# Conv-attention hybrid on 8 cores: expert shares of three images summed by a VectorE reduction in place of GpSimd's tree

### What is the reference?

```python
x = x + conv3x3(group_norm(x)) + bias                    # layer 0, 32 images of 128 channels x 32 x 32
t = tokens(x)                                            # 1024 tokens x 128 channels an image
t = t + attention_and_small_ffn(layer_norm(t))           # 16 heads of 8, softmax over 1024 tokens
# the last part: 8 experts, the best 2 of each token weighed
n = layer_norm(t)
router_probs = softmax(n @ router_w + router_b)
top_p, top_i = top_k(router_probs, 2); top_p = top_p / sum(top_p)
expert_out = einsum('bnd,edc->bnec', n, expert_w) + expert_b
t = t + einsum('bnk,bnkc->bnc', top_p, take_along_axis(expert_out, top_i[..., None], axis=2))
```

### What was edited?

For the blocks that GpSimd added (`mix`), VectorE now adds the shares itself, right behind the gating of the block's second half: one `tensor_reduce` over the 8 shares of each channel into a new tile `shares_sum`, read with a stride of 128 elements, and one `tensor_tensor` that adds it to `x2`. Between them, and ahead of the first, VectorE waits for its own instruction before. `mix` and its calls leave GpSimd's stream; what waits for `mixed_ready` (VectorE's turn of the image, and its gating two blocks on) is as before.

```diff
+        shares_sum = sb("shares_sum", [128, C])
...
-            def mix(at, stages, base, where, blk):
-
-                tiles = of(at)
-                wait_taken(pool, base, where, "expert_bias", blk // 4, 0)
-                wait_taken(pool, base, where, "expert", blk, 1)
-                pair = tiles.gated[:, blk % 2, :, :]
-                link(nc.gpsimd.tensor_tensor(pair[:, 0, :], pair[:, 0, :], pair[:, 1, :], ALU.add))
-                link(nc.gpsimd.tensor_tensor(pair[:, 0, 0:256], pair[:, 0, 0:256], pair[:, 0, 256:512], ALU.add))
-                link(nc.gpsimd.tensor_tensor(pair[:, 0, 0:128], pair[:, 0, 0:128], pair[:, 0, 128:256], ALU.add))
-                nc.gpsimd.tensor_tensor(tiles.x2[:, blk, :], tiles.x2[:, blk, :], pair[:, 0, 0:128],
-                                        ALU.add).then_inc(mixed_ready, 1)
...
-                if "finish" in stages:
-                    mix(finish, stages, base, where, 0)
...
                     taken(last)
+                    if j == 1:
+                        dve.wait_ge(job_taken, base + (number + 1))
+                        link(nc.vector.tensor_reduce(shares_sum[:], tiles.gated[:, i % 2, :, :]
+                                                     .rearrange("p j (a c) -> p c (j a)", a=4), axis=AX.X, op=ALU.add))
+                        nc.vector.tensor_tensor(tiles.x2[:, i, :], tiles.x2[:, i, :], shares_sum[:],
+                                                ALU.add).then_inc(mixed_ready, 1)
```

More of the change, by code:

```diff
@@ L1554, in step_program @@
                     layer_rstd(1, step, 0)
-                if "finish" in stages:
-                    mix(finish, stages, base, where, 1)
                 if "half0" in stages:
@@ L1561, in step_program @@
                     layer_rstd(0, conv, 1)
-                if "finish" in stages:
-                    mix(finish, stages, base, where, 2)
-                    mix(finish, stages, base, where, 3)
                 if "attend" in stages and "second" not in stages and "half0" not in stages:
                     layer_rstd(1, step, 0)
-                if "finish" in stages:
-                    mix(finish, stages, base, where, 4)
-                    mix(finish, stages, base, where, 5)
                 if "pre" in stages:
                     image_rstd(pre)
[L1572 to L1575, removed]
                 pool.sem_clear(pool_step)
```

### What did one profiled run look like?

How to read it: one execution, slowest core, us unless ns; L and a number is a source line. 1 busy time by engine, 2 the same in 40 slices (tenths; PEclk the granted TensorE clock), 3 DMA queues, 4 the chain that set the end, 5 groups by cost and what they waited for, 6 DMA issues and landing times.

```text
span 577.9 us, 15073 instructions; the slowest of 8 cores (576.4 to 577.9 us)
## 1 busy us (share of the span) xinstructions
PE 536.4 (93%) x6336; PEld 186.1 (32%) x6343; DVE 411.6 (71%) x1122; ACT 507.7 (88%) x604; POOL 165.8 (29%) x222
## 2 busy tenths in 40 slices
PE   8998997999889999999998998999989889999997
PEld 3432221322222333223222432233214322422575
DVE  5786948968886977767657886655655678487776
ACT  2159999999999998999999999999998899799652
POOL 5110102034035101026765002047720102454130
PEclk9999999999999999999999999999999999999999
DMA  4510010004320000032322000231330000000021
GB/s 113 125 36 2 2 37 1 1 7 143 113 75 1 1 3 1 13 81 80 84 75 40 2 2 3 42 107 38 113 70 2 3 1 1 2 1 2 7 40 40
DMA packets 28676, 21.82 MB, mean 38 GB/s; under 512 B 18928, under 2 KB 21176, under 8 KB 28608
## 3 DMA queue, kind: packets, MB, share of 16 engines
q1 hardware_dynamic: 27600, 20.34, 13.0%
q10 hardware_dynamic: 1008, 0.51, 0.4%
HBM read 11.34 MB, written 8.39 MB: 34 GB/s over the span
## 4 chain that ended last, share of the span: by engine, by line
PE 46%; ACT 42%; DVE 10%; issue 1%; POOL 1%; DVEq 0%; POOLq 0%
ACT probs L1319 41%; PE sums_acc L908 17%; PE bank L921 8%; PE scores L887 7%; PE bank L800 6%; PE scores L921 3%; PE scores L781 2%; PE scores L800 1%; PE sums_acc L921 1%; DVE block_stats L1712 1%; DVE hidden L2075 0%; DVE values L1907 0%; ACT keys_queries L1335 0%; DVE sums L1978 0%; ACT hidden L1335 0%
## 5 line engine op out<-in xcount | busy, mean ns | idle before, releaser
L1319 ACT ACTIVATE probs<-scores 128x1024 f32<-128x1024 f32 x512 | 478.7, 1071 | 22.1 <-PE scores L887 20.3
L908 PE MATMUL sums_acc<-probs,values 128*32 128x512 f32 x2048 | 266.9, 603 | 1.6 <-DVE sums L1978 1.2
L887 PE MATMUL scores<-keys_queries 32*128 32x512 f16 x1024 | 101.2, 384 | 27.5 <-ACT probs L1319 25.5
L887 PEld LDWEIGHTS scores<-keys_queries 32*128 32x128 f16 x1024 | 26.1, 91 | 155.7 <-ACT probs L1319 129.9
L908 PEld LDWEIGHTS sums_acc<-probs,values 128*32 128x32 f32 x2048 | 43.3, 108 | 71.2 <-issue 61.0
L1456 POOL TENSOR_TENSOR variance<-token_stats,eps 128x4 f32<-128x4 f32 (+1 forms) x33 | 6.9, 210 | 197.6 <-DVE token_stats L1715 189.8
L1487 POOL TENSOR_TENSOR hidden<-hidden 128x512 f32<-128x512 f32 x22 | 28.2, 1283 | 73.3 <-DVE x L2071 54.4
L2075 DVE TENSOR_TENSOR hidden<-bank,gates_unscaled 128x512 f32<-128x512 f32 x44 | 30.3, 689 | 23.2 <-PE bank L921 21.4
L800 PE MATMUL bank<-padded,w_conv 128*128 128x512 f16 x162 | 39.9, 384 | 0.0
L921 PE MATMUL bank<-w_expert,normed 128*32 128x512 f16 x540 | 37.4, 379 | 0.3 <-DVE hidden L2075 0.3
L1458 POOL TENSOR_TENSOR rstd<-variance,minus_half 128x4 f32<-128x4 f32 (+1 forms) x33 | 32.1, 972 | 2.6
(11 more groups left out here) (371 smaller groups left out, 638.1 us busy)
## 6 DMA issues: line engine op xcount, KB each, us to landing
key_rows<-turned SPq DMA_DIRECT2D x12, 256.0 KB
query_rows<-turned SPq DMA_DIRECT2D x12, 256.0 KB
keys_queries<-key_rows SPq DMA_DIRECT2D x12, 256.0 KB
keys_queries<-query_rows SPq DMA_DIRECT2D x12, 256.0 KB
image<-in_x SPq DMA_DIRECT2D x3, 512.0 KB, 4.0
out_image<-image_out SPq DMA_DIRECT2D x32, 32.0 KB, 2.0
sums<-in_conv_w SPq DMA_DIRECT2D x1, 576.0 KB, 5.9
image<-in_x SPq DMA_DIRECT2D x2, 256.0 KB, 3.8
```

Source lines behind the costliest of these rows:

```text
L887: last = nc.tensor.matmul(scores[pair % 3][:, head % 2 * HALF:(head % 2 + 1) * HALF], keys[rows, quad, 128 * blk:128 * (blk + 1)], queries ...
L908: last = nc.tensor.matmul(sums_acc[STRIP * head:STRIP * (head + 1), :], values[:, blk, 8 * (quad // 2) + 2 * head + quad % 2, :], probs[:, ...
L1319: nc.scalar.activation(probs[:, at % RING, :], scores[at % 3][:, :], ACT.Exp, scale=SCORE_SCALE).then_inc(probs_ready, 1)
```

### How long did it take before?

| what | before |
|---|---|
| measured time, median of 3 | 580.53 us (580.31 to 580.66) |
| the profiled execution, time / span | 579.79 us / 577.9 us |
| TensorE (PE) busy | 536.4 us, 93% |
| ScalarE (ACT) busy | 507.7 us, 88% |
| VectorE (DVE) busy | 411.6 us, 71% |
| GpSimd (POOL) busy | 165.8 us, 29% |
| granted TensorE clock, mean of each core | 0.999 to 1.000 |
| chain of waits that ended last | PE 46%, ACT 42%, DVE 10%, POOL 1% |

### What did the forecast say?

TensorE and ScalarE were taken as nearly full, with VectorE acting by freeing the bank. Losses of 2 us (first image), 1 (second), 3 and 2 (last step) made 8, less 2 for relief: net +6 us, 586.5 us, range 581.5 to 592.

### Did it help?

Run time went up by 4.2%.

The changed kernel took 604.43 us (median; 602.87 to 604.55) beside 580.43 us for the kernel before: a ratio of 1.0415, 95% interval 1.0401 to 1.0428. That is 24 us more. The prediction was 586.5 us with a range up to 592, so the time lies far outside it.

What follows compares the result with a forecast made beforehand.

Steps and rivals of the forecast that it cites:

- The kernel is bound by TensorE and ScalarE together: Where the change acts, both nearly full, 9.5 to 10.0 and 9.3 to 10.0 of 10 us; VectorE's takes release expert jobs.
- GpSimd's tree was off the path: GpSimd's tree is almost never waited for; VectorE lost 1.1 us to it, so what leaves GpSimd is off the path.
- The direction, slower: Whole kernel: chance 0.83 of slower, 0.1 of within 0.2%, 0.07 of faster by over 0.2%.
- the way that was named for the other side: VectorE's relief equals the added work where it matters, TensorE's slack of about 0.4 us a group absorbs the rest: 579.5 us.
- The price of the reduction: VectorE's reduction of 1024 elements takes 1.22 us; with the sum (0.35) and two waits about 1.7 us a block.
- The sum by idle time: Dense stretches: added 1.7 us a block set against VectorE's idle time; first image, 0.5 short over some four blocks, 2 us.
- The second image: Its dense stretch: VectorE idle 1.8 us of 4, about even with the added work; 1 us for bad moments.
- The last step: VectorE idle 2.15 us of 15, three blocks bring 5.1: 3 us, and 2 more for two dense blocks ahead.
- The two blocks ahead of them: Two dense blocks ahead of the last step's three: 2 us more.
- Relief from GpSimd's absence: Some 2 us come back, as GpSimd's work no longer stretches VectorE's; two normalisations took 1.59 us beside the tree, 0.35 elsewhere.

### Why was the prediction wrong?

The main cause of the measured outcome: VectorE's new reduction holds it for 2.00 us behind every second expert product, and TensorE, which can't write the one PSUM tile that both share until VectorE has taken the product before, stands idle meanwhile, and ScalarE behind it. With the reduction left out and the rest of the change kept (VectorE adds one share to `x2`), the kernel took 579.65 us, ratio 0.9991 (0.9981 to 1.0001) to the kernel before; with it, 604.43 us, ratio 1.0415.

What was right:

- The kernel is bound by TensorE and ScalarE together, and VectorE acts on them through the hand-over of the bank. ScalarE's wait for scores rose from 20.3 to 41.0 us, and TensorE's expert products, which had waited 0.3 us for the gating multiply, waited 13.8.
- GpSimd's tree was off the path: without it and without the reduction nothing was gained.
- The direction, slower, and the way that was named for the other side: if relief and slack absorb what is added, about 579.5 us. That is what came when only 0.31 us a block was added (579.65 us); which of the two absorbed it was not measured.

What failed:

- **The price of the reduction, the largest miss.** It was taken from another pass over 1024 elements, 1.22 us, one that reads neighbouring elements. The reduction reads 8 elements that lie 512 bytes apart, and took 2.00 us. Over neighbouring elements, with as many read and written, it took 1.220 us and the kernel 589.80 us, ratio 1.0170 (1.0151 to 1.0188). So the size that was assumed fits a dense read, and the stride is 14.6 of the 24 us. A strided reduction of 512 elements took 1.07 us, so each further element costs 1.81 ns ((2003 - 1074) / 512), which leaves a fixed part of 0.145 us; if the dense one has the same fixed part, it comes to 1.05 ns. The Trainium skill, "SBUF — State Buffer", section "Door 1: The DMA port swizzle", says that SBUF has lines of 16 bytes and that an access which crosses to a new line pays a penalty; by that note 512 bytes between elements is the bad case, and the trace agrees, 2.00 against 1.22 us, though no other distance was run that would show the lines as the reason. The Trainium skill, "VectorE: DVE Perf Modes", section "The perf-mode tier table", puts `tensor_reduce` at 1x, one element a cycle, for f32; at the 0.96 GHz of the same page that is 1.04 ns an element, an estimate. The trace agrees for neighbouring elements (1.05 ns) and not for the strided ones (1.81 ns).
- **The sum by idle time.** The forecast took VectorE's idle share in each stretch and charged only what exceeded it: 2, 1 and 5 us for the three images, less 2 for relief. With the reduction at just the assumed 1.22 us, the three stretches lost 4.4, 3.4 and 1.6 us on core 3. The second image, where VectorE had been idle 4.4 of 10 us, lost over three times its forecast of 1 us, because idle time isn't free when it is spent waiting for a product that another engine is just making. Meanwhile TensorE makes the next product, then waits for VectorE, and only one of the two works. In the changed kernel a pair of expert jobs took 5.11 us in place of 3.94, with VectorE at 8.5 us of 10 and TensorE at 7.6: neither full.
- **The last step**, where VectorE was busiest (12.85 of 15 us), was given the largest share, 5 us, and had the smallest at that price, 1.6 us. The sum put three blocks into the 15 us with 2.15 us of idle time. In the kernel before only two second halves are gated there (at 511.04 and 514.62 us on core 0), so by its own rule the term was about 1.2 us (3.4 less 2.15) and not 3. The two blocks ahead of them, put at 2 us, cost 0.3. There the expert jobs are fewer, 12 and not 16, in groups 35 to 59 and not 43 to 63. Standing apart alone does not make a reduction free: in the second step the first two, behind groups 44 and 48, put the exponentials 3.1 us back at 2.00 us each and 1.6 at 1.22 us each. Why the last step got off so lightly was not tested.
- **Relief from GpSimd's absence.** It was put at 2 us off the time, read from two normalisations that took 1.59 us beside the tree, against 0.35 each elsewhere. (The row with the 0.35 us is that of another instruction, but without the tree the normalisations did take 343 ns.) VectorE's work did shrink by 11 us (411.6 plus the 6.9 added, against 407.5, in the kernel without the reduction), yet the time didn't move, since there VectorE wasn't what decided. With the reduction in place it counts for more than was thought: putting GpSimd's tree back beside it cost another 11.5 us (615.97 us, ratio 1.0624, 1.0606 to 1.0642). The normalisations went from 343 to 509 ns, while the reduction stayed at 2.00 us. The Trainium skill, "SBUF — State Buffer", section "Who interferes with whom", says that `tensor_scalar` can contend with GpSimd over a shared pair of ports and that `tensor_reduce` on this chip never does. The trace agrees on both; the reduction took 2.00 us even with GpSimd at work beside it for 1.87 us of it. Of the 11.5 us, 5 to 8 are this stretching and 3 to 7 are TensorE's clock, which fell to half three to six times on each core there, an estimate from the cores with few and with many such falls.

What stays open: whether the length of a single hold or VectorE's whole work in the dense groups sets the price. Cutting the reduction in two halves of 1.07 us, with 0.56 us more work a block (the reductions 2.15 us for 2.00, the sums into `x2` 0.70 for 0.29), took 607.19 us, ratio 1.0466 (1.0446 to 1.0486). By the starts of the exponentials it was 1.2 us ahead of the changed kernel at the start of the third step and gave this back in that step's first eight groups, then lost 7.9 us for 4.4 in the last step. Through the dense groups VectorE was busy 9.66 of 10 us there, against 8.50 in the changed kernel. So both seem to count, and neither was measured alone.

### What carries over to other kernels?

Price a reduction by its read pattern: here elements 512 bytes apart cost 1.81 ns each against 1.05 for neighbours, and that made 14.6 us of a 24 us loss. Work put into an engine that frees a single shared buffer is paid in the distance between two hand-overs, not in the idle share of the stretch: ask how long until the next product is ready (1.2 us here from the hand-over) and what stands in the engine's stream until then. Every job that goes through the buffer pays, not only the one that was looked at. And an engine that is off the path, as GpSimd was, is a good place to leave work while the engines beside it have room: taking its tree away gained nothing (579.65 us), but the same tree beside the reduction cost 11.5 us.

### What did the runs show of the hardware that was not expected?

TensorE's granted clock fell to half (0.50, the level of 1.2 GHz) for some 3 us at a time within the expert stretches of the three kernels in which TensorE had waited there for 1.8 us or more at once. In the kernel before, in the one without the reduction and in the one with the dense reduction, where no such wait reached 1.6 us on core 3, it fell to half on no core there. In the changed kernel it fell once on six of the eight cores, in the last step, behind an idle time of 1.97 to 2.00 us. Cores 1 and 5 had the same idle time (1.96 and 1.97 us) and kept the full clock, so such a wait can bring the fall and need not. With the reduction in halves it fell up to three times on a core, with GpSimd's tree beside the reduction three to six times. This is the timeline of TensorE in the changed kernel, core 3, where the same kind of product takes 0.83 us and then 1.53:

```profile
535.02 0.83 PE L922 MATMUL bank<-w_expert,normed 128*32 128x512 f16 x12 [1.97 <-DVE hidden L2050]
...
537.43 1.53 PE L922 MATMUL bank<-w_expert,normed 128*32 128x512 f16 x12
```

So a wait that another engine causes can be paid a second time, in matmuls at half speed. What a fall costs can be read by comparing cores. With the reduction in halves it fell at the start of the third step on cores 0, 4 and 5 and not on the other five; in the first eight groups of that step the three lost 4.0 us to the kernel before and the five 2.5 to 2.6, so it cost 1.4 us. In the first eight groups of the last step it fell on all cores but core 7, which lost 2.3 us where the others lost 3.2 to 3.4, so about 1.0 us. In the changed kernel, from group 48 of the last step on, cores 1 and 5 lost 3.2 us without a fall and the six others 3.2 to 3.8 with one. So in the profiled execution at most 0.6 us of the loss is this fall. Over the four executions the cores with a mean clock of 0.990 to 0.993 spanned 602.0 to 602.7 us and those at 0.999 or 1.000 spanned 599.8 to 600.9, so up to about 2 us of the median 604.43 go with a lower clock, and the rest of the 24 us stands without it.
